# The causal mask of the signs on VectorE, and V's bias added inside its PSUM bank

## What was changed

The multiplication of a tile's diagonal block of signs by the mask moves from GpSimd (slot s, tile s + 2, behind the weights of tile s) to VectorE (slot s, tile s + 1, behind the accumulation, ahead of V's low part and of the maxima). Where V stands in a score buffer, VectorE adds the bias in place in PSUM; ScalarE's high part and VectorE's low part then read PSUM, ScalarE copies the odd tile to `v_rows` in a second instruction, and the scores of tiles 4 and 5 wait for V's low part instead of its bias. Where V stands in `mb`, all is as before, but for the start.

```diff
@@ -354,6 +354,10 @@
             r = slot % TILES - VP_SLOTS[0]
             return sc[:, r, 512:1024] if 0 <= r < SCORE_RING else mb
 
+        def v_whole(bank, unit):
+
+            return bank[:, 0:256 if unit == TILES // 2 - 1 else 512].rearrange("p (t n) -> p t n", n=2 * DH)
+
         def norm_bank(n, last):
 
             return mb[:, :] if last and n >= KD else sc[:, n % 2, 512:1024]
@@ -621,7 +625,7 @@
                     pe.wait_ge(lt_lo, turn * (2 * KD) + last_norm + 1 + TP_RING)
                 in_bank = vp_at(tile - i - SCORE_RING + i % 2, turn == BATCH, turn) if i in (4, 5) else None
                 if in_bank:
-                    pe.wait_ge(vraw_ready, it * ITER_VP + in_bank[0] + 1)
+                    pe.wait_ge(v_lo, it * ITER_VP + in_bank[0] + 1 + VRAW_RING)
                 if i in (0, 4):
                     pe.wait_ge(qk_lo, it * ITER_PJ + 4 * head + i // 2 + 2 + RAW_RING)
                 pe.wait_ge(negmax_ready, it * SLOTS + tile + 1)
@@ -845,9 +849,14 @@
                 act.wait_ge(rot_done, n + 1)
                 copy(qk[:, ring, c % 2, 0, HALF * (c // 2):HALF * (c // 2 + 1)], swp[:, c % RAW_RING, :]).then_inc(qk_hi, 1)
 
-            def v_high(n, ring, unit):
+            def v_high(n, ring, unit, bank):
                 act.wait_ge(vraw_ready, n + 1)
-                copy(v_split(ring, 0, unit), v_unit(ring, unit)).then_inc(v_hi, 1)
+                if bank is mb:
+                    last = copy(v_split(ring, 0, unit), v_unit(ring, unit))
+                else:
+                    copy(v_split(ring, 0, unit), v_whole(bank, unit))
+                    last = copy(v_rows[:, v_odd(ring, unit), :], bank[:, 256:512])
+                last.then_inc(v_hi, 1)
 
             def weights_high(n, loads, pair_ring, chunk, ring):
                 act.wait_ge(ws_in[ring], loads * 16)
@@ -896,7 +905,7 @@
                 vp = vp_at(s - V_HI_LAG, last, turn)
                 if vp:
                     n, pair, unit = vp
-                    v_high(it * ITER_VP + n, pair % 2, unit)
+                    v_high(it * ITER_VP + n, pair % 2, unit, v_bank(s - V_HI_LAG))
                 if s % 2 == 0 and s >= 4 and not (last and s - 4 >= SLOTS):
                     z_high((s - 4) // 2, it)
                 if not (last and s >= SLOTS):
@@ -956,14 +965,14 @@
             first_weights(W_CHUNKS - 1)
             act.wait_ge(const_in, 16 * CONSTS)
             for c in range(2):
-                v_high(c, 0, c)
+                v_high(c, 0, c, mb)
                 qk_high(c, c, 0)
             for tile in range(2):
                 signs(tile, 0)
-            v_high(2, 0, 2)
+            v_high(2, 0, 2, mb)
             qk_high(2, 2, 0)
             qk_high(3, 3, 0)
-            v_high(3, 0, 3)
+            v_high(3, 0, 3, mb)
             for s in range(FIRST_SLOT):
                 if s < W_CHUNKS:
                     first_weights(W_CHUNKS + s)
@@ -1135,17 +1144,19 @@
                 nc.vector.scalar_tensor_tensor(part[:, ring, :], src, bias, cos_t[:, cols], ALU.add, ALU.mult)\
                     .then_inc(raw_ready, 1)
 
-            def v_bias(n, ring, unit, bank):
+            def v_bias(n, ring, unit, bank, in_place):
                 dve.wait_ge(vp_ready, n + 1)
                 dve.wait_ge(v_lo, n + 1)
                 for j in range(2):
-                    last = nc.vector.tensor_tensor(v_rows[:, v_odd(ring, unit) if j else 0, :], bank[:, 256 * j:256 * (j + 1)],
-                                                   bias_sb[:, ring, 0:2 * DH], ALU.add)
+                    whole = bank[:, 256 * j:256 * (j + 1)]
+                    to = whole if in_place else v_rows[:, v_odd(ring, unit) if j else 0, :]
+                    last = nc.vector.tensor_tensor(to, whole, bias_sb[:, ring, 0:2 * DH], ALU.add)
                 last.then_inc(vraw_ready, 1)
 
-            def v_low(n, ring, unit):
+            def v_low(n, ring, unit, bank):
                 dve.wait_ge(v_hi, n + 1)
-                low(v_split(ring, 1, unit), v_unit(ring, unit), v_split(ring, 0, unit)).then_inc(v_lo, 1)
+                whole = v_unit(ring, unit) if bank is mb else v_whole(bank, unit)
+                low(v_split(ring, 1, unit), whole, v_split(ring, 0, unit)).then_inc(v_lo, 1)
 
             def weights_low(n, pair_ring, chunk, ring):
                 dve.wait_ge(ws_hi, n + 1)
@@ -1153,6 +1164,13 @@
 
             def first_weights(n):
                 weights_low(n, n // W_CHUNKS, n % W_CHUNKS, n % WS_RING)
+
+            def mask_signs(tile, it):
+
+                i = tile % TILES
+                diag = sg_tile(tile)[:, P * i:P * (i + 1)]
+                dve.wait_ge(sign_ready, it * SLOTS + tile + 1)
+                nc.vector.tensor_tensor(diag, diag, mask_sb[:, :], ALU.mult).then_inc(sign_masked, 1)
 
             def maxima(tile, it):
 
@@ -1205,10 +1223,12 @@
                 projected_out = s % 2 == 0 and s >= 4 and not (last and s - 4 >= SLOTS)
                 if s % 2 and s >= 5 and not (last and s - 5 >= SLOTS):
                     accumulate((s - 5) // 2, it, b)
+                if not (last and s + 1 >= SLOTS):
+                    mask_signs(s + 1, it)
                 vp = vp_at(s - V_LO_LAG, last, turn)
                 if vp:
                     n, pair, unit = vp
-                    v_low(it * ITER_VP + n, pair % 2, unit)
+                    v_low(it * ITER_VP + n, pair % 2, unit, v_bank(s - V_LO_LAG))
                 if projected_out:
                     z_low((s - 4) // 2, it)
                 if not (last and s + 1 >= SLOTS):
@@ -1224,7 +1244,7 @@
                     n, pair, unit = vp
                     if unit == 0:
                         dve.wait_ge(bias_in[pair % 2], it * 16 + 16 * (pair // 2 + 1))
-                    v_bias(it * ITER_VP + n, pair % 2, unit, v_bank(s - 1))
+                    v_bias(it * ITER_VP + n, pair % 2, unit, v_bank(s - 1), v_bank(s - 1) is not mb)
                 if not (last and s + 1 >= SLOTS):
                     negate(s + 1, it)
                 if projected_out:
@@ -1268,13 +1288,13 @@
             dve.wait_ge(const_in, 16 * CONSTS)
 
             def first_v_bias(unit):
-                v_bias(unit, 0, unit, first_v_bank(unit))
+                v_bias(unit, 0, unit, first_v_bank(unit), False)
 
             def first_rotate_parts(c):
                 rotate_parts(c, c, 0, first_qk_bank(c))
 
             def first_v_low(unit):
-                v_low(unit, 0, unit)
+                v_low(unit, 0, unit, mb)
 
             dve.wait_ge(bias_in[0], 16)
             first_rotate_parts(0)
@@ -1289,6 +1309,7 @@
             first_v_bias(2)
             first_v_low(2)
             first_v_bias(3)
+            mask_signs(0, 0)
             maxima(0, 0)
             negate(0, 0)
             first_v_low(3)
@@ -1365,13 +1386,6 @@
             pool.wait_ge(zero_done, 1)
             pool.wait_ge(const_in, 16 * CONSTS)
 
-            def mask_signs(tile, it):
-
-                i = tile % TILES
-                diag = sg_tile(tile)[:, P * i:P * (i + 1)]
-                pool.wait_ge(sign_ready, it * SLOTS + tile + 1)
-                nc.gpsimd.tensor_tensor(diag, diag, mask_sb[:, :], ALU.mult).then_inc(sign_masked, 1)
-
             def rotate_add(n, heads, c):
 
                 pool.wait_ge(raw_ready, n + 1)
@@ -1410,8 +1424,6 @@
                     denominators((s - 4) // 2, it)
                 if not (last and s >= SLOTS):
                     weights(s, it)
-                if not (last and s + 2 >= SLOTS):
-                    mask_signs(s + 2, it)
 
             def first_add(c):
                 rotate_add(c, 1, c)
@@ -1424,8 +1436,6 @@
             first_low(0)
             first_low(1)
             first_add(2)
-            mask_signs(0, 0)
-            mask_signs(1, 0)
             first_low(2)
             first_add(3)
             first_low(3)
```

## The computation

```python
x = x + attn(layernorm(x)); x = x + ffn(layernorm(x))
# attn:
q = rotary(x W_Q + b_Q); k = rotary(x W_K + b_K); v = x W_V + b_V
scores = where(causal, q k^T / sqrt(128), 0)
max_v = max(abs(scores))
sgn = sign(scores)
attn_w = sgn * exp(sgn * scores - max_v)
z = (attn_w / (sum(abs(attn_w)) + 1e-6)) v
out = z W_O + b_O
# ffn: down(silu(gate(x)) * up(x)), weights from integers
```

## Baseline

| | |
|---|---|
| time, median of 3 | 2155.51 us (2151.37 to 2156.35) |
| profiled execution | 2149.38 us, span 2147.1 us |
| mean granted TensorE clock | 0.994 |
| TensorE matmul busy | 2071.9 us (96%) |
| TensorE weight load busy | 1890.3 us (88%) |
| VectorE (DVE) busy | 1794.9 us (84%) |
| ScalarE (ACT) busy | 1715.6 us (80%) |
| GpSimd (POOL) busy | 1652.7 us (77%) |

### Its profile

The page is one execution under the profiler, slowest core; times in us unless marked ns, Lnnn a source line. Parts: engine busy times, 40 slices in busy tenths (PEclk is TensorE's granted clock), DMA queues, the critical chain, the costliest instruction groups (busy, mean ns, idle before and its releaser), DMA issues.

```text
span 2147.1 us, 42589 instructions
## 1 busy us (share of the span) xinstructions
PE 2071.9 (96%) x14032; PEld 1890.3 (88%) x14032; DVE 1794.9 (84%) x4646; ACT 1715.6 (80%) x3911; POOL 1652.7 (77%) x1845
## 2 busy tenths in 40 slices
PE   5999999999999999999999999999999999999998
PEld 4888888888999899998998999989989899988887
DVE  5889899888988888888888988888888888886643
ACT  2888888888888888888888888888888888894332
POOL 2878888788888888887888888888888888872332
PEclk8999999999999999999999999999999999999999
DMA  5433233233422222223322222224222222221000
GB/s 164 121 91 96 88 101 91 56 106 92 126 77 78 77 80 79 79 59 92 108 72 79 82 77 77 82 72 131 63 72 79 68 77 82 50 62 50 21 20 30
DMA packets 76825, 172.13 MB, mean 80 GB/s; under 512 B 11456, under 2 KB 28224, under 8 KB 72512
## 3 DMA queue, kind: packets, MB, share of 16 engines
q1 hardware_dynamic: 76608, 169.43, 27.3%
HBM read 78.16 MB, written 24.12 MB: 48 GB/s over the span
## 4 chain that ended last, share of the span: by engine, by line
PE 74%; DVE 8%; POOL 6%; ACT 5%; DMA 4%; issue 3%; SPq 0%; DVEq 0%; ACTq 0%; POOLq 0%
PE sc L580 27%; PE zp L580 20%; PE mb L580 12%; PE tp L642 9%; PE tp L580 3%; DMA swp<-raw 3%; POOL swp L1380 2%; POOL e_sb L1392 2%; PE zp L658 2%; DVE e_sb L1162 1%; ACT sg L863 1%; POOL qk L1385 1%; DVE acc L1185 1%; DVE raw L1133 1%; DVE wt L1020 1%
## 5 line engine op out<-in xcount | busy, mean ns | idle before, releaser
L1392 POOL TENSOR_TENSOR e_sb<-e_sb,sg 128x128 f32<-128x128 f32 (+7 forms) x512 | 684.9, 1338 | 149.9 <-ACT e_sb L869 149.9
L580 PE MATMUL sc<-qk 128*128 128x256 f32 (+2 forms) x2304 | 543.0, 362 | 12.5 <-POOL qk L1385 6.7
L580 PEld LDWEIGHTS sc<-qk 128*128 128x128 f32 x2304 | 375.0, 191 | 54.1 <-DVE neg_max L1168 8.7
L869 ACT ACTIVATE e_sb<-e_sb,neg_max 128x128 f32<-128x128 f32 (+7 forms) x512 | 398.3, 778 | 25.3 <-DVE neg_max L1168 25.1
L580 PE MATMUL zp<-wt,v_sb 128*128 128x256 f32 x3072 | 410.4, 283 | 7.6 <-DVE acc L1185 7.3
L580 PEld LDWEIGHTS zp<-wt,v_sb 128*128 128x128 f32 x3072 | 392.9, 191 | 22.2 <-issue 12.3
L1162 DVE CUSTOM_DVE_ANT_0 e_sb<-sc,sg 128x128 f32<-128x128 f32 (+7 forms) x512 | 383.6, 749 | 24.0 <-POOL sg L1373 22.3
L580 PE MATMUL mb<-xt,wqkv 128*128 128x512 f32 x1512 | 399.5, 400 | 1.7 <-DVE part L1135 1.1
L1020 DVE TENSOR_TENSOR wt<-tp,wt 128x128 fp32r<-128x128 f32 (+2 forms) x768 | 364.2, 502 | 15.3 <-ACT wt L840 15.0
L840 ACT ACTIVATE wt<-tp 128x128 fp32r<-128x128 f32 (+2 forms) x768 | 334.8, 455 | 52.0 <-PE tp L642 51.9
L1380 POOL TENSOR_TENSOR swp<-swp,part 128x512 f32<-128x512 f32 x256 | 335.2, 1309 | 45.1 <-DVE part L1135 26.4
(11 more groups left out here) (95 smaller groups left out, 2861.4 us busy)
## 6 DMA issues: line engine op xcount, KB each, us to landing
swp<-raw SPq DMA_DIRECT2D x512, 128.0 KB, 2.3
wqkv<-wqkv_kept SPq DMA_DIRECT2D x24, 1536.0 KB, 6.9
wqkv_kept<-wqkv SPq DMA_DIRECT2D x8, 1536.0 KB, 5.1
wo<-wo_kept SPq DMA_DIRECT2D x24, 512.0 KB, 3.3
w_stage<-w_attn SPq DMA_DIRECT2D x32, 256.0 KB, 3.1
bias_sb<-biases SPq DMA_DIRECT2D x32, 130.0 KB, 2.3
xn<-x SPq DMA_DIRECT2D x4, 1024.0 KB, 6.3
wo_kept<-wo SPq DMA_DIRECT2D x8, 512.0 KB, 6.5
```

The source lines that it names most:

```text
L580: last = nc.tensor.matmul(dst, stat[a], mov[c], start=start and n == 0, stop=stop and n == 2, skip_group_check=not check)
L869: nc.scalar.activation(e, e, ACT.Exp, bias=neg_max[:, tile % TILES:tile % TILES + 1]).then_inc(exp_ready, 1)
L1392: nc.gpsimd.tensor_tensor(e, e, sg_tile(tile), ALU.mult).then_inc(w_ready, 1)
```

## Forecast, written ahead of the run

TensorE was taken to bound the steady part (257.72 of 260 us busy); VectorE's sum of about 257 us plus waits on ScalarE gave 267, 2.7% longer, lowered to 1.8%: 2195 us, range 2135 to 2255.

## On the chip

Change in run time: +3.9%.

The changed kernel took 2240.22 us (2235.53 to 2242.29) beside 2155.78 us for the one before (2151.37 to 2156.35): ratio 1.0393, 95% interval 1.0377 to 1.041, so 3.9% slower. The profiled execution's span grew from 2147.1 to 2237.3 us. TensorE's granted clock was 0.992 on average (0.994 before), a difference of 0.2% that cannot make 3.9%.

The account below looks back on a forecast made before the run.

Parts of the forecast that it names:

- The wait that was forecast: On VectorE, each mask, with both operands in SBUF, waits 0.30 us for GpSimd, beside about 0.2 us of work.
- The sum for VectorE: VectorE's work per 260 us: 228.5 plus 71 masks x 0.50, less 6.6 for V's subtractions, about 257 us.
- V's term: On VectorE, 18 V subtractions per 260 us each lose a 0.37 us wait by reading PSUM: 6.6 us less.
- The step that failed: VectorE's idle time absorbs some of the masks, so the stretch's 2.7% lengthening becomes a forecast of 1.8%.
- 10 us of waiting for ScalarE's copy of z: VectorE keeps its waits on ScalarE's zt, about 4%, so about 257 us of work becomes a 267 us stretch.
- The rival that did not come: Masks fill VectorE's idle time, GpSimd's freed 32 us removes VectorE's waits, TensorE's gaps close: 2135 us; chance of faster 0.23.

## Looking back

### Why the prediction had the direction and missed the size

**The cause.** The masks on VectorE cost the time, and about two thirds of that is waiting for GpSimd. In the changed kernel the 512 masks took 206 ns at the shortest, 2168 at the longest, 282.6 us in all (552 ns each). With their first operand taken from PSUM, so that only one came from SBUF, they took 270 to 292 ns, and the kernel 2183.7 instead of 2240.2 us; with no masks 2155.3 us. So of 84.9 us, 56.5 go away with the second SBUF operand, and 28.4 are the work and place of the masks. By the ratios to the kernel before (1.0393, 1.0155 and 1.0023), which were measured beside each of them, it is 51 of 80 us. Of the 28.4 us a part belongs to that variant alone, whose mask is itself longer (280 against 206 ns). The Trainium skill ("SBUF — State Buffer", section "Who interferes with whom") says that a VectorE instruction with two SBUF inputs contends with a GpSimd instruction that reads SBUF, and that one with at most one, outside certain fast modes, does not. By that rule, the trace agrees on both sides: up to 2168 ns with two, at most 292 with one.

**The wait that was forecast: right.** The prediction read it from V's subtraction, which took 969 ns on average where 681 was the shortest, and gave a mask 0.2 us of work and 0.30 us of wait. Measured were 0.206 us, and 0.346 of wait.

**The sum for VectorE: right in total, in part by luck.** The prediction took 512 masks at 0.50 us, less 128 V subtractions at 0.37, which makes 209 us more over the run; the busy time rose by 206.5. But the instructions' durations add up to more. The masks took 282.6 us, V's subtractions 46 less (130.1 to 83.7), and an operation outside the sum grew: the instructions of the normalisations of x took 27 us more (the main one 405 ns before and 1211 in the changed kernel, 500 to 1600 us). That is 263 us. Records of VectorE overlap (a mask of 0.21 us starts at 544.75 and the next instruction at 544.88), and busy time counts the overlap once. This hid the missing term. V's term, too, holds only without the masks: with V's part alone VectorE was busy 41 us less and the kernel took 2141.3 us, 0.4% less than before. Beside masks on VectorE it gave nothing that can be seen: the masks alone made the kernel 3.88% longer, the whole change 3.93%, since V's subtraction had already mostly stopped waiting (777 ns).

**The step that failed: how much of it VectorE's idle time would absorb.** The prediction put VectorE at 257 us of work in a stretch that took 260 before, allowed 10 us of waiting for ScalarE's copy of z (267, or 2.7%), and then lowered it to 1.8% because idle time would absorb some of the masks. No row stood behind this lowering, and the 10 us had already let the idle time shrink from 31.5 us. The same work now takes 271.8 us (299 tiles in 1100 us before, 286 after; 260 x 299/286), of which VectorE works 256 (245.05 of 260, scaled by the same factor). The idle time is 16 us, not the 10 that were allowed nor the 8 that the lowered figure leaves. The wait for the copy of z was smaller than allowed, 7 of the 16 us (29.7 in the 1100). What was missing is 5 us of a kind that the rows before could not contain, in which the maxima waited for the mask that VectorE itself had just issued (20.2 in the 1100, 36.5 in the whole run), and 4 us of smaller waits. Over the run, idle time took in 116 of the 206.5 us (VectorE's idle time fell from 352 to 236 us), and 90 came through, where the forecast let 39 of 209 through. The runs show how the room shrinks as the engine fills: from no masks to masks with a PSUM operand VectorE was busy 104.8 us more and the kernel took 28.4 us more; from there to the changed kernel it was 121.4 and 56.5.

**TensorE ran with gaps.** It was busy 257.7 of 260 us, and 249.0 after. Its idle time before the scores rose from 12.5 to 58.1 us, 56.3 of it waiting for the negated maxima that release a score buffer. Of the 90 us in the span, 62 are idle time of TensorE; its busy time, for the same instructions, is 28 us longer (2071.9 to 2099.9), and why was not examined.

**The rival that did not come: GpSimd's freed time.** The strongest way to the other side was that GpSimd's freed time would remove VectorE's waits. One of these did go: before the reciprocals VectorE was idle 36.6 us in 1100, and 0.6 after. But without its masks GpSimd also lost the halt for the signs before each of them. Without any mask the kernel took 2155.3 us, more than the 2141.3 with the masks on GpSimd; with a bare wait for the signs put back on GpSimd, and no mask, it took 2131.1. Between these two the normalisation of x went from 1396 to 404 ns and VectorE's busy time from 1775.2 to 1748.8 us. The instructions of the normalisations were together 28.6 us shorter, which covers it, and most of the lost time arose at them. No run took the normalisation out alone. The prediction had no term for the lost halt. So moving the masks, with V's part in place, cost 98.9 us (2141.3 to 2240.2): 10.3 saved on GpSimd, 24.3 for its lost halt, 28.4 for the work and place of the masks on VectorE and 56.5 for their wait.

### What to carry to other kernels

Moving an instruction from GpSimd to VectorE does not make them independent: here, with both its operands in SBUF, it waited for whatever GpSimd was doing, and the record shows this as busy time. Look at the spread between the shortest and the mean duration of such instructions, and count the difference as work of the engine. When the receiving engine then comes near to full, do not take its idle time as room, since part of it is waiting within a chain that the new instruction makes longer.

### What had not been expected of the hardware

- An instruction with one tensor from SBUF was held up too: the normalisation (a tensor_scalar, fp32, from SBUF to SBUF, 128x256, with two values per partition, also in SBUF) took 404 ns with GpSimd's halt and 1396 on average without it. Without the halt 22 of the 32 were held up, and each of them ended about 0.15 us after a GpSimd instruction. The Trainium skill ("SBUF — State Buffer", section "Who interferes with whom") says that tensor_scalar can enter modes that use both port pairs and then contends with GpSimd. By that rule, the trace agrees on the wait. It does not show such a mode in the speed, as 404 ns is close to the 418 of a subtraction of the same width with one PSUM operand, so the reason stays open.
- A semaphore wait of GpSimd that guards nothing made this kernel 1.1% faster (2155.3 to 2131.1 us), by changing when GpSimd works.
- Two dependent VectorE instructions in a row, mask and maxima, left VectorE idle for about 0.19 us between them where nothing stood in between (20.2 us in 105 cases).
